# Turn back in halves of channels over eight banks, one ScalarE table in the layers, routing counts on TensorE, fewer filler products in the experts' loop

### What is the reference?

```python
for i in range(4):                       # Fourier layers
    x1 = irfft2(mix(rfft2(v)[modes], W1, W2))
    x2 = einsum('bcxy,cd->bdxy', v, w_w[i]) + w_b[i]
    v = x1 + x2
    v = (v - mean) * rsqrt(var + 1e-5) * bn_g[i] + bn_b[i]   # over images and pixels
    if i < 3: v = relu(v)
h = v @ q_w + q_b
h = h + attention(layernorm(h))          # 2048 tokens of 64
logits = layernorm(h) @ Wr + br
top, idx = top_k(logits, 2)
gates = softmax(top)
for e in range(64):
    out += combine[:, e] * (relu(xf @ W1[e] + b1[e]) @ W2[e] + b2[e])
```

### What was edited?

Five things are done.

1. The last transpose of the mixing is cut into four (half of the channels, real or imaginary part). The first `spread` of a layer waits for two of the four and writes PC and PD; the second waits for all four and writes PA and PB, with no wait for the first turned block. `conv(0, 0)` and `conv(0, 1)` are no longer issued ahead of the loop.
2. ScalarE loads the table of the square root once at the start; the loads in the layers and around the last norm are taken out. The norm has five chained steps, not eight, and its second product goes to another bank.
3. ScalarE copies the logits out of PSUM, and the search for the two largest goes half by half.
4. The counts per expert are accumulated by TensorE over the 16 token tiles, with a product of ones; the counts of the tiles before are added in the same way behind the triangular product in PB. The rounding up to tiles is done by adding and subtracting 12582912. 64 filler products stand ahead. `texf` is computed after the slots.
5. The filler in the experts' loop is 2 products per turn, not 4. That ahead of the loop was 48 products after 28 scatters had been issued; it is 44 after 26 scatters have landed and 12 after the rest.

```diff
 # VectorE, mixing
-                for n, base in ((1, 1024), (0, 2560), (2, 0)):
+                for n, base in ((1, 1024), (0, 2560)):
...
+                dve.wait_ge(m_full, 2 * l + 2)
+                for h in range(2):
+                    for r in range(2):
+                        P = banks[:, r * 32 + h * 16:r * 32 + h * 16 + 1024]
+                        src = bass.AP(P.tensor, P.offset, [P.ap[0], [1, 16], [512, 2], [64, 16]])
+                        dve.transpose(ysp[:, 2, r, h * 16:(h + 1) * 16, :], src).then_inc(m_free, 1)
 # VectorE, inverse, turn
-                    P = banks[:, 0:2048]
+                    P = banks[:, 2048:4096] if p == 0 and h == 0 else banks[:, 0:2048]
 # TensorE, inverse
-                    pe.wait_ge(z_free, l * JN + 2 * p + h)
+                    if p > 0:
+                        pe.wait_ge(z_free, l * JN + 2 * p + h)
+                    out_banks = PC + PD if p == 0 and h == 0 else PA + PB
...
-                else:
-                    pe.wait_ge(m_free, 3 * l + 2)
-                    conv(0, 0)
-                pe.wait_ge(m_free, 3 * l + 3)
+                pe.wait_ge(m_free, 6 * l + 4)
                 spread(0, 0)
-                if not first:
-                    conv(0, 1)
+                pe.wait_ge(m_free, 6 * l + 6)
                 spread(0, 1)
+                pe.wait_ge(z_free, l * JN + 1)
...
-                        if not first and (p > 0 or c > 1):
+                        if not first:
                             conv(p, c)
 # ScalarE
+            act.preload_act_table(ACT.Sqrt)
             act.wait_ge(marks_set, 7)
...
-                act.preload_act_table(ACT.Copy)
                 negate(l)
...
                 norm(l)
-                act.preload_act_table(ACT.Relu)
                 act.wait_ge(bn_done, l + 1)
                 forward(l)
-            act.preload_act_table(ACT.Copy)
...
-            act.preload_act_table(ACT.Sqrt)
             act.wait_ge(bn_sq, 2 * LAYERS - 1)
             act.activation(bn[:, 5:6], bn[:, 4:5], ACT.Sqrt).then_inc(bn_sq, 1)
-            act.preload_act_table(ACT.Identity)
...
+            for b in range(2):
+                act.wait_ge(lg_full, b + 1)
+                act.activation(lg[:, b * 512:(b + 1) * 512], PA[b][:, :], ACT.Copy).then_inc(lg_ready, 1)
 # VectorE, norm
-                step(dve.tensor_copy(bn[:, 2:3], PD[0][:, 0:1]))
-                step(dve.tensor_tensor(bn[:, 3:4], bn[:, 0:1], bn[:, 2:3], ALU.subtract))
-                step(dve.tensor_tensor(bn[:, 3:4], bn[:, 3:4], bn[:, 3:4], ALU.mult))
-                dve.tensor_tensor(bn[:, 3:4], bn[:, 3:4], bn[:, 1:2], ALU.add).then_inc(bn_mm, 1)
+                step(dve.tensor_tensor(bn[:, 3:4], bn[:, 0:1], PD[0][:, 0:1], ALU.subtract))
+                dve.scalar_tensor_tensor(bn[:, 3:4], bn[:, 3:4], bn[:, 3:4], bn[:, 1:2], ALU.mult, ALU.add).then_inc(bn_mm, 1)
+                step(dve.tensor_scalar(bn[:, 2:3], PD[0][:, 0:1], -1.0, None, ALU.mult))
...
-                step(dve.tensor_tensor(bn[:, 7:8], bn[:, 2:3], bn[:, 8:9], ALU.mult))
-                step(dve.tensor_tensor(bn[:, 9:10], cur[:, 130:131], bn[:, 7:8], ALU.subtract))
-                step(dve.tensor_copy(bn[:, 10:11], bn[:, 9:10]))
+                step(dve.scalar_tensor_tensor(bn[:, 9:10], bn[:, 2:3], bn[:, 8:9], cur[:, 130:131], ALU.mult, ALU.add))
 # VectorE, routing
             for b in range(2):
-                dve.wait_ge(lg_full, b + 1)
-                step(dve.tensor_copy(lg[:, b * 512:(b + 1) * 512], PA[b][:, :]))
-            for t in range(TT):
-                top = dve.max(...)
+                dve.wait_ge(lg_ready, b + 1)
+                for t in range(b * 8, b * 8 + 8):
+                    top = dve.max(mx[:, t * 8:t * 8 + 8], lg[:, t * 64:t * 64 + 64])
...
-            for t in range(TT):
-                step(dve.tensor_tensor(before[:, (t + 1) * 64:(t + 2) * 64], before[:, t * 64:(t + 1) * 64],
-                                       PC[t // 8][:, (t % 8) * 64:(t % 8 + 1) * 64], ALU.add))
-
-            step(dve.tensor_scalar(base, before[:, TT * 64:(TT + 1) * 64], 1.0 / 128, None, ALU.mult))
-            more = grouped(sq[:, 0:960], 15)
-            step(dve.tensor_tensor(more, spread(base, 15), iota[:, 1:16].unsqueeze(1).to_broadcast([128, 64, 15]), ALU.is_gt))
-            step(dve.tensor_reduce(ntile, more, mybir.AxisListType.X, ALU.add))
+            step(dve.tensor_scalar(base, PC[0][:, 0:64], 1.0 / 128, -0.50390625, ALU.mult, ALU.add))
+            step(dve.tensor_scalar(base, base, 12582912.0, None, ALU.add))
+            step(dve.tensor_scalar(ntile, base, -12582912.0, 0.0, ALU.add, ALU.max))
...
+            dve.wait_ge(pos_full, 1)
-            for b in range(2):
-                step(dve.tensor_tensor(pos_[:, b * 512:(b + 1) * 512], PB[b][:, :], before[:, b * 512:(b + 1) * 512], ALU.add))
 # TensorE, routing
+            keep_busy(64, PD[1])
             pe.wait_ge(chosen_ready, 1)
...
+            for t in range(TT):
+                last = pe.matmul(PC[0][:, 0:64], ones_m[:, :], chosen[:, t * 64:(t + 1) * 64], start=(t == 0), stop=(t == TT - 1))
+            last.then_inc(tot_full, 1)
             for b in range(2):
-                pe.matmul(PC[b][:, :], ones_m[:, :], chosen[:, b * 512:(b + 1) * 512], start=True, stop=True)
...
+                pe.matmul(PB[b][:, :], tri16[:, :], chosen[:, b * 512:(b + 1) * 512], start=True, stop=False)
+            for s in range(TT - 1):
+                for b in range(2):
+                    lo = max(s + 1, 8 * b)
+                    n = 8 * b + 8 - lo
+                    if n > 0:
+                        earlier = chosen[:, s * 64:(s + 1) * 64].unsqueeze(1).to_broadcast([128, n, 64])
+                        last = pe.matmul(PB[b][:, (lo - 8 * b) * 64:512], ones_m[:, :], earlier, start=False, stop=(s == 8 * b + 6))
+            last.then_inc(pos_full, 1)
 # TensorE, experts
-                    keep_busy(4, PA[g % 2])
+                    keep_busy(2, PA[g % 2])
...
-            pe.wait_ge(mostly_sent, 1)
-            keep_busy(48, PA[0])
+            pe.wait_ge(scattered, NMOST * 16)
+            keep_busy(44, PA[0])
+            pe.wait_ge(scattered_rest, (32 - NMOST) * 16)
+            keep_busy(12, PA[0])
```

More of the change, by code:

```diff
@@ L23 @@
 XG = 8
+NMOST = 26
 PARTS = (8, 4, 2, 2)
@@ L156, in vit_tower @@
         first, second, chosen = tail(1024), tail(1024), tail(512).bitcast(bf16)
-        before = tail(17 * 64)
         pos_ = xc[:, 0:1024]
@@ L255, in vit_tower @@
         proj_full, gelu_ready, lg_full = sem("proj_full"), sem("gelu_ready"), sem("lg_full")
+        lg_ready, pos_full = sem("lg_ready"), sem("pos_full")
         dif_ready, exp_ready, comb_ready = sem("dif_ready"), sem("exp_ready"), sem("comb_ready")
@@ L262, in vit_tower @@
                                                          sem("slot_ready"))
-        scattered, mostly_sent = sem("scattered"), sem("mostly_sent")
+        scattered, scattered_rest = sem("scattered"), sem("scattered_rest")
         first_sent, wd_in = sem("first_sent"), [sem(f"wd_in{s}") for s in range((SLOT_TILES - EXPERTS) // 4)]
@@ L416, in _ @@
                 further(n)
-            sp.wait_ge(scattered, 32 * 16)
+            sp.wait_ge(scattered, NMOST * 16)
+            sp.wait_ge(scattered_rest, (32 - NMOST) * 16)
             for g in range(GROUPS):
@@ L455, in _ @@
                 pool.wait_ge(pixels_sent[h], 256)
-            fills = ((xt[64:65, :], 1.0), (rt[64:65, :], 1.0), (ones_m[:, :], 1.0), (run[0][:, 0:64], 0.0), (run[1][:, 0:64], 0.0), (before[:, 0:64], 0.0))
+            fills = ((xt[64:65, :], 1.0), (rt[64:65, :], 1.0), (ones_m[:, :], 1.0), (run[0][:, 0:64], 0.0), (run[1][:, 0:64], 0.0))
             for n, (dst, value) in enumerate(fills):
@@ L467, in _ @@
                     pool.indirect_dma_start(slots_x, bass.IndirectOffsetOnAxis(ap=slot[:, k * TT + t:k * TT + t + 1], axis=0),
-                                            xn[:, t * 64:(t + 1) * 64], None).then_inc(scattered, 16)
-                    if k * TT + t == 27:
-                        pool.sem_inc(mostly_sent, 1)
+                                            xn[:, t * 64:(t + 1) * 64],
+                                            None).then_inc(scattered if k * TT + t < NMOST else scattered_rest, 16)
             for g in range(GROUPS):
@@ L681, in mixing @@
                 dve.tensor_copy(cur[:, :], params[:, l, :]).then_inc(cur_ready, 1)
-                for n, base in ((1, 1024), (0, 2560), (2, 0)):
-                    dve.wait_ge(m_full, 2 * l + 1 + n // 2)
+                for n, base in ((1, 1024), (0, 2560)):
+                    dve.wait_ge(m_full, 2 * l + 1)
                     P = banks[:, base:base + 1536]
@@ L720, in step @@
                     ins.then_inc(bn_chain, 1)
-                    dve.wait_ge(bn_chain, l * 8 + n[0])
+                    dve.wait_ge(bn_chain, l * 5 + n[0])
                 dve.wait_ge(stat_done, (l + 1) * JN * NC)
@@ L726, in norm @@
```

(67 more changed lines are left out.)

### What did one profiled run look like?

How to read it: one execution, slowest core, us unless ns; L and a number is a source line. 1 busy time by engine, 2 the same in 40 slices (tenths; PEclk the granted TensorE clock), 3 DMA queues, 4 the chain that set the end, 5 groups by cost and what they waited for, 6 DMA issues and landing times.

```text
span 964.4 us, 24031 instructions
## 1 busy us (share of the span) xinstructions
PE 696.5 (72%) x10852; PEld 423.8 (44%) x10852; DVE 586.7 (61%) x780; ACT 325.8 (34%) x454; POOL 89.8 (9%) x112
## 2 busy tenths in 40 slices
PE   5859994666679956666799699978979840359920
PEld 2546663111455531114455365546356730238820
DVE  1255876897468868983688689756145668014412
ACT  0203556930035569401245595012422110024300
POOL 2000000000000000000000000000010002733375
PEclk7577997688689976897899889999986775669955
DMA  8200001001300000013000000020150000246211
GB/s 292 81 11 6 10 8 66 1 1 66 134 2 2 2 1 1 1 67 117 18 2 2 2 3 3 26 108 13 28 209 1 1 0 7 64 101 159 61 29 42
DMA packets 38655, 42.19 MB, mean 44 GB/s; under 512 B 26733, under 2 KB 32666, under 8 KB 37786
## 3 DMA queue, kind: packets, MB, share of 16 engines
q1 hardware_dynamic: 35066, 32.28, 10.7%
q0 software_dynamic: 3488, 8.39, 3.0%
HBM read 32.26 MB, written 8.39 MB: 42 GB/s over the span
## 4 chain that ended last, share of the span: by engine, by line
PE 63%; DVE 19%; POOL 6%; issue 5%; ACT 2%; DMA 2%; SPq 1%; POOLq 0%; DVEq 0%; ACTq 0%
PE banks L1264 11%; PE banks L1245 6%; PE banks L1159 6%; PE banks L1174 5%; PE banks L1233 5%; DVE pool L654 4%; PE banks L1254 4%; DVE pool L643 4%; POOL slots_x L467 3%; PE banks L1143 3%; POOL big L483 3%; PE banks L1520 3%; DVE pool L698 2%; PE banks L1413 2%; PE banks L1332 2%
## 5 line engine op out<-in xcount | busy, mean ns | idle before, releaser
L511 ACT ACTIVATE big<-banks,cur 128x512 f32<-128x512 f32 x192 | 121.4, 683 | 180.3 <-PE banks L1264 180.3
L704 DVE BATCH_NORM_STATS2 pool<-big 128x6 f32<-128x512 f32 x192 | 120.6, 677 | 57.3 <-ACT big L511 57.3
L1264 PEld LDWEIGHTS banks<-tyx,pool 64*128 64x128 f32 x1536 | 98.3, 197 | 86.0 <-issue 74.0
L1264 PE MATMUL banks<-tyx,pool 64*128 64x128 f32 x1536 | 116.7, 295 | 10.0 <-DVE pool L698 10.0
L643 DVE STREAM_TRANSPOSE pool<-big 128x1024 f32<-128x1024 f32 x96 | 111.8, 1224 | 16.6 <-PE banks L1159 11.4
L1159 PE MATMUL banks<-pool,fyw 32*32 32x512 f32 x1536 | 70.9, 763 | 58.8 <-DVE pool L654 43.4
L497 ACT ACTIVATE big<-big,bn 128x1024 f32<-128x1024 f32 x96 | 109.0, 1227 | 0.0
L698 DVE STREAM_TRANSPOSE pool<-banks 128x2048 f32<-128x2048 f32 x24 | 88.0, 3666 | 18.0 <-PE banks L1233 18.0
L1174 PE MATMUL banks<-pool,fxs 64*64 64x384 f32 x384 | 67.9, 830 | 9.2 <-DVEq L658 5.0
L1245 PE MATMUL banks<-big,cur 64*64 64x512 f32 x512 | 70.0, 617 | 0.2 <-ACT big L511 0.2
L1413 PE MATMUL banks<-ident 128*128 128x256 bf16 x324 | 48.5, 311 | 29.0 <-POOLq L470 28.3
(11 more groups left out here) (242 smaller groups left out, 827.6 us busy)
## 6 DMA issues: line engine op xcount, KB each, us to landing
pool<-in_L_tok_fw SPq DMA_DIRECT2D x24, 768.0 KB, 5.6
pool<-in_w_first SPq DMA_DIRECT2D x4, 1024.0 KB, 9.0
slots_x<-big POOLq DMA_DIRECT2D x2, 1536.0 KB, 8.0
pool<-slots_x SPq DMA_DIRECT2D x24, 128.0 KB, 2.6
slots_y<-big POOLq DMA_DIRECT2D x24, 128.0 KB, 2.6
pool<-in_w_two SPq DMA_DIRECT2D x32, 32.5 KB, 2.0
pool<-in_x SPq DMA_DIRECT2D x64, 8.0 KB
pool<-in_L_ffn_W SPq DMA_DIRECT2D x32, 32.0 KB, 2.0
```

Of the source, the lines that this page charges most:

```text
L511: act.activation(dst, P[c % 2].rearrange("p (h n) -> p h n", h=2), ACT.Identity, bias=cur[:, 128:129]).then_inc(free, 1)
L704: dve.bn_stats(stats[:, (2 * p + a) * NC + c, :], src).then_inc(stat_done, 1)
L1264: last = pe.matmul(o, zt[m, p % 2, c * 4 + k, :], tyx[m, :], start=False, stop=(k == 3))
```

### How long did it take before?

| what | value |
|---|---|
| median of 3 runs | 965.45 us (965.43 to 980.57) |
| the profiled execution, its own time | 966.21 us |
| its span in the profile | 964.4 us |
| mean granted TensorE clock | 0.815 of full speed |
| TensorE busy | 696.5 us (72%) |
| VectorE busy | 586.7 us (61%) |
| ScalarE busy | 325.8 us (34%) |
| GpSimd busy | 89.8 us (9%) |
| chain that ended last | PE 63%, DVE 19%, POOL 6%, issue 5%, ACT 2%, DMA 2% |

### What happened to the run time?

The kernel now needs 2.8% less time.

The changed kernel takes 937.22 us (median of 4 runs, 931.71 to 939.15), the kernel before 965.44 us (4 runs, 955.77 to 980.57). The ratio, without the 980.57 us execution, which fell into a slower state of the chip, is 0.972, 95% interval 0.968 to 0.977: faster by 2.3 to 3.2%. The profiled execution took 939.15 us and has a span of 937.4 us, 27.0 us less than the span before.

The account below looks back on a forecast made before the run. TensorE was taken to bound the layers and experts' loop, VectorE then GpSimd the routing's end. Savings of 11 + 3 + 10 + 5 + 1 = 30 us gave 935.5; with 1.5 us kept back, 937 us, range 929 to 946.

Parts of the forecast that it names:

- Turn back: Start of the turn back, three layers: half the last transpose and the second spread leave the chain, 3.8 us a layer, 11 in all.
- roughly 0.3 us comes back: Turn back, per layer: about 0.3 us returns to the chain because the second convolution is no longer done in a wait.
- Norms: Norms of the three layers: no table load before the rectifier and fewer steps save 0.9 us a layer, 3 in all.
- Routing: Routing: additions, compare, reduce, copies and offsets shortened or moved save 12 us; TensorE's sums take part back, net 10 us.
- The rival: Routing fillers at half clock delay counts 5 us, sums 3; experts' loop loses about 25: 968 us; overall same 0.07, slower 0.01.
- Experts' loop: Experts' loop, TensorE always busy: two fewer filler products at full clock save 0.24 us in each of 22 groups, 5 us.
- Start of the loop: Start of the experts' loop: filler set nearer to it should spare the first groups the half clock, 1 us.
- Scatters and gathers: Scatters and gathers on GpSimd: stay as they are.
- that reserve: Whole kernel: 1.5 us kept back from the 30 us sum for what comes back at new waits.

### Why was the prediction right, and where its terms were off?

Predicted were 937 us (929 to 946), measured 937.22. The main cause of the outcome is that steps and waits left the chain. In the routing it is 10.8 us, most of them because TensorE took over the counts that VectorE had added up in sixteen steps. In the experts' loop it is 6.4, because two of four filler products a turn are gone and the loop starts at full clock. The norms bring 2.9, and the start of the turn back about 7. The span is shorter by 27.0 us. That the median lies 0.22 us from the forecast is chance: single executions ran from 931.71 to 939.15 us, and some terms were too large where others were too small.

- **Turn back, predicted 11 us (3.8 a layer): too large.** The forecast took half a transpose (1.2 us) and the second spread (2.95 us) off the chain in each layer and put 0.3 us back. With the old turn back alone put back into the changed kernel, the stage from the last transpose to the norm takes 287.2 us over the three layers, against 280.5 us on average over five kernels with the new one: 6.7 us (8.3 in the profiled run of the changed kernel). Up to the first rows the mechanism was right: in the traces before and after they come 3.7 us earlier in the second layer and 4.0 in the third. The step that failed is "roughly 0.3 us comes back" for the second convolution. It now stands between the first and second rows and took 1.87 us in the second layer at a granted clock of 0.55 (1.02 us at 1.00 later in the same layer), and the way from the first rows to the norm became 1.4 us longer in the second layer and 1.1 in the third. The step also left out a wait in the first layer: sixteen small loads are issued one after the other for 9.9 us after the mixing, and TensorE can't start before they land. There the first rows came 2.6 us earlier, and having the first spread wait for the whole transpose cost nothing. In the other two layers that wait cost 0.4 to 0.9 and about 1.0 us up to the first rows and did not show at the norm (281.5 us in one run), so by these figures most of the gain is that of the eight banks.
- **Norms, predicted 0.9 us each: right.** From the aggregate to the rectifier 5.7 us became 4.9, 4.7 and 4.7, and 4.6 to 4.9 in every norm of the six other kernels. The table load took 1.28 us, but half of it hid VectorE's steps. No run puts the table load or the longer norm back by itself, so the split between the two is not shown. The page "ScalarE: Activation LUTs" of the Trainium skill (What ACT_TABLE_LOAD costs) puts a switch of table at 1283 ns and a drain of 1380 ns behind it. The trace agrees on the 1283 ns; the drain did not show (the next instruction of ScalarE began 0.02 us after the load), and the measurement decides.
- **Routing, predicted net 10 us: right, 10.8.** The forecast took 12 us off and put TensorE's 4 us back but for the 3 that run beside VectorE's steps; that makes 11, and 10 was written. Moving the counts to TensorE is 7.4 us of it: with them back on VectorE and all else as changed, 18.2 us pass from the end of the choice to the first scatter, not 10.8. TensorE's sums took 4.3 us, as the 4 us of the prediction. VectorE's steps beside them ended 0.45 us before. The search by halves and ScalarE's copies brought 1.7 us, since from the second half's logits to the end of the choice 10.2 us became 8.5; this is read from the two traces. Of the last 1.7 us, 0.85 lie between the choice and the first addition (2.15 us before, 1.30 with the counts put back), where TensorE's products now run at full clock; the rest was not tried by itself. One size was misread: the 1.9 us of idle time counted with the running additions held 1.4 us of waiting for TensorE, and such a wait is still there.
- **The rival, 64 fillers at half clock that hold the counts up by 5 us and a loop that falls to half clock: it did not happen.** The fillers did begin at half clock: the granted clock was 0.50 from their start at 771.09 us to 774.3 and 1.00 after that. So they took 8.60 us in all and ended 0.08 us after the choice. They also bring little: without them the stage is 1.9 us longer and the median, 937.91 us, is the same within its interval. The experts' loop stayed at a clock of 1.00, even with no filler at all.
- **Experts' loop, predicted 5 us for two fillers fewer: right, 4.8.** Twenty-two groups at 2.117 us instead of 2.335. With four fillers the period is 2.34 us, with none 1.91 us. The page "TensorE: Matmul & The Clock Gate" of the Trainium skill (Wait — 56ns, not 53.3ns?) gives N / 2.4 GHz + about 2.5 ns from one product to the next at full clock, an estimate of 0.11 us for these 256 columns. The trace agrees: 0.44 us for four.
- **Start of the loop, predicted 1 us: too small, 1.8.** From the landing of the first two groups to the first second product 4.1 us became 2.2. Before, the 48 fillers ended 16 us ahead of the first group's transposes and the clock was back at 0.50, where two transposes took 0.69 us; now 12 of the fillers end 0.8 us ahead, and the two take 0.44. This was read from the two traces, and not tried by itself.
- **Scatters and gathers, predicted unchanged: right.** 0.6 and 0.2 us longer.

The terms summed to 30 us, of which 1.5 were kept back. Measured in the spans were 27.0. What saved the sum was that reserve, the routing and the loop's start, against the turn back's miss. The two profiled executions were both among the slower of their kernel, and the one of the changed kernel lost several us in the attention block: from the third rectifier to the logits it took 226.4 us, where six kernels that are the same there took 217.8 to 221.6. So the sum agrees with the median to a few us at best.

### What carries over to other kernels?

When a wait is taken away, look at what was being done inside it: work that was free there (here a convolution) comes back at full price behind it. And look at what comes next to last, such as a row of small loads issued one by one, since it becomes the new bound. Filler products on an engine that is already busy all of the time cost their own length (0.11 us each here, on the chain): try none before halving them, since the kernel without any was the shortest of all here, 928.94 us in one run. Where two engines take turns on short steps, it can pay to move a serial scan into accumulation on the other engine: here sixteen small operations went, and the stage became 7.4 us shorter although TensorE then works on four to five times the columns. And set the sums of one pair of traces beside a third trace before you trust a difference of a few us.

### What did the runs show of the hardware that was not expected?

- TensorE's clock came back within its own sums: without the fillers the granted clock was 0.50, 0.58 and 1.00 in three stretches of 3 us, so a block of 40 products that started at half clock took 6.3 us against 4.3, and not twice as long.
- Kernels whose instructions are the same up to the logits reached them between 761.5 and 769.0 us. Part of it is the clock that TensorE happens to have in short stages: the same first spread of the third layer took 1.63 us in one and 2.94 us in another, and the eight products L1428 of the attention block 3.59 us in one and 7.03 in another. A term of 2 us can't be told from one pair of traces in such a stage.
- A load of 4 partitions of pixels held SyncE's queue for 0.43 us in most cases, and one of 3 partitions of the grid 0.72 us; sixteen of them make 9.9 us.
